# A graph layer on one core: order of the edge work, the updates between the stages, norms and split parts of the node stage

**Profile.** How to read it: one execution, slowest core, us unless ns; L and a number is a source line. 1 busy time by engine, 2 the same in 40 slices (tenths; PEclk the granted TensorE clock), 3 DMA queues, 4 the chain that set the end, 5 groups by cost and what they waited for, 6 DMA issues and landing times.

```text
span 1734.7 us, 31983 instructions
## 1 busy us (share of the span) xinstructions
PE 1676.0 (97%) x10006; PEld 1454.9 (84%) x10007; DVE 1426.1 (82%) x2865; ACT 1015.8 (59%) x1982; POOL 881.6 (51%) x801
## 2 busy tenths in 40 slices
PE   7999999999999999999999999999879999999995
PEld 5578888888888888888888888888668888888884
DVE  8878877778778777877787778777369999999996
ACT  1256666666666666666666666666335555555555
POOL 1027777777777777777777777777500000000000
PEclk9999999999999999999999999999989999999998
DMA  4447777667777776655555556565499988889862
GB/s 128 165 143 227 237 228 232 227 217 232 239 227 237 227 237 219 191 184 193 182 193 182 193 182 193 182 193 182 151 356 355 354 314 325 323 317 338 313 228 82
DMA packets 129683, 395.77 MB, mean 228 GB/s; under 512 B 21333, under 2 KB 54863, under 8 KB 129631
## 3 DMA queue, kind: packets, MB, share of 16 engines
q1 hardware_dynamic: 84959, 278.93, 49.5%
q0 software_dynamic: 37632, 109.25, 16.7%
q10 hardware_dynamic: 7040, 6.93, 1.1%
HBM read 247.95 MB, written 147.46 MB: 228 GB/s over the span
## 4 chain that ended last, share of the span: by engine, by line
PE 83%; DVE 8%; ACT 3%; issue 3%; DMA 2%; ACTq 0%; SPq 0%; DVEq 0%
PE ps L810 33%; PE ps L798 32%; PE ps L889 7%; PE ps L917 3%; DVE lows L1283 2%; DVE lows L1275 2%; PE ps L886 1%; PE ps L736 1%; PE ps L887 1%; DMA early<-binned_rows 1%; PE ps L744 1%; ACT late L659 1%; PE ps L754 1%; ACT early L659 1%; PE ps L755 1%
## 5 line engine op out<-in xcount | busy, mean ns | idle before, releaser
L520 POOL DMA_INDIRECT binned_rows<-late,at x784 | 877.2, 1119 | 360.8 <-issue 195.0
L810 PEld LDWEIGHTS ps<-w_va,lows 128*128 128x128 f32 x4704 | 585.2, 188 | 45.3 <-DVE late L1191 40.8
L810 PE MATMUL ps<-w_va,lows 128*128 128x264 f32 x4704 | 611.2, 286 | 2.0 <-DVE late L1191 2.0
L798 PE MATMUL ps<-lows,w_in 128*128 128x512 f32 x2352 | 580.7, 394 | 1.2 <-issue 1.2
L798 PEld LDWEIGHTS ps<-lows,w_in 128*128 128x128 f32 x2352 | 427.1, 187 | 91.8 <-issue 1.4
L1137 DVE TENSOR_TENSOR lows<-ps,lows 128x512 fp32r<-128x512 f32 x392 | 269.4, 687 | 90.9 <-ACT ps L577 89.1
L1191 DVE TENSOR_TENSOR late<-ps,late 128x512 f32<-128x512 f32 x392 | 252.5, 686 | 70.4 <-ACT late L590 70.4
L590 ACT ACTIVATE late<-kept,minus_base 128x32 f32<-128x32 f32 x196 | 63.5, 324 | 384.7 <-DVE kept L1180 384.7
L1131 DVE TENSOR_TENSOR lows<-early,lows 128x1024 fp32r<-128x1024 f32 x196 | 240.1, 1225 | 55.2 <-ACT lows L567 54.6
L575 ACT ACTIVATE lows<-ps,cols 128x512 fp32r<-128x512 f32 x392 | 266.9, 681 | 9.7 <-PE ps L798 3.7
L577 ACT ACTIVATE ps<-ps,cols 128x512 f32<-128x512 f32 x392 | 256.5, 654 | 0.0
(11 more groups left out here) (150 smaller groups left out, 1184.0 us busy)
## 6 DMA issues: line engine op xcount, KB each, us to landing
early<-binned_rows SPq DMA_DIRECT2D x147, 819.0 KB, 6.4
early<-in_edge_attr SPq DMA_DIRECT2D x196, 512.0 KB, 4.0
binned_rows<-late SPq DMA_DIRECT2D x49, 477.8 KB
binned_rows<-late,at POOLq DMA_INDIRECT x784
late<-in_x_cols SPq DMA_DIRECT2D x49, 128.0 KB, 2.6
x_update<-late SPq DMA_DIRECT2D x49, 128.0 KB, 2.6
late<-in_x SPq DMA_DIRECT2D x11, 512.0 KB, 5.5
late<-x_update SPq DMA_DIRECT2D x11, 512.0 KB, 6.7
```

What stands on the lines that cost most here:

```text
L520: pool.indirect_dma_start(rows, bass.IndirectOffsetOnAxis(ap=at[:, u, j:j + 1], axis=0), row[:, u, j, :], None, bounds_check=bound, oob_is ...
L798: last = pe.matmul(ps[:, 2 * u + m, :], w_in[b][:, k, m * P:(m + 1) * P], e_t[a][:, u, k, :], start=(k == 0 and a + b == 0), stop=(k == KC ...
L810: last = pe.matmul(ps[:, 4 + j, 0:VA], x_t[a][:, u, k, j * P:(j + 1) * P], w_va[b][:, k, :], start=(k == 0 and a + b == 0), stop=(k == KC ...
```

**Starting point.**

| what | value |
|---|---|
| time, median of 3 | 1737.72 us (1735.8 to 1737.73) |
| profiled execution, its span | 1736.59 us, 1734.7 us |
| busy in the span | PE 1676.0, DVE 1426.1, ACT 1015.8, POOL 881.6 us |
| 130 to 1240 us (edge loop) | PE busy 1105.40 of 1110, DVE 881.72, ACT 724.38 |
| 1477 to 1585.2 us (three node batches) | PE busy 106.04 of 108.2, DVE 105.39, ACT 59.39, DMA 0.89 at 323 GB/s |
| one batch of four bins | 36.08 us (1440.61 to 1476.71) |
| a whole part's sum on PE | 2.67 us (12 passes, L889) |
| statistics of four bins on DVE | 1.41 us (L1297) and 0.3 us (L1301) |
| eight transposes on PE | 1.04 us (L903) |

**Reference program.**

```python
h = relu(edge_attr @ W_v2e + b_v2e)            # 100000 x 256
v = h @ W_V + b_V
alpha = leaky_relu(sum_per_head((h @ W_K + b_K) * att_r), 0.2)
w = softmax of alpha over the edges of one node (seg = src)
out = segment_sum(v * w, seg) + att_r          # 6250 x 256
out = layernorm(out) * g0 + b0
out = layernorm(out + relu(out @ W_rff + b_rff)) * g1 + b1
upd = relu(concat(relu(out), x) @ W_upd + b_upd)
result = layernorm(x + upd)
```

**Change tried.**

- Edge loop: ScalarE and VectorE handle one half of the hidden block, then the edges' cut, then the other half (before: both halves, then the edges). The last block is computed for two row tiles instead of four.
- Between the stages: 16 products instead of 17 (one moves to the setup), their input loaded four at a time ahead of the end; ScalarE issues the stores; the sync queue waits for the stores only before the first load of node rows.
- First norm: the rows with gain and shift, which VectorE made from two row vectors, are now the transposed operand `y_t` turned back by TensorE and copied by ScalarE.
- Second and third norm: the mean comes from a sum that the operation before gives off, bin by bin; the variance is a sum of squares on ScalarE.
- Two of three parts are split instead of two of four. Most offsets are set anew.

```diff
-TAKE, MAKE_Y, ADD_ATT, STATS_Y = 3, 3, 7, 7
-ROOT_Y, SCALE_Y, NORM_Y, TURN_Y = 9, 9, 11, 11
-GAIN_Y, SHIFT_Y, Y_T, PRODUCT_1 = 11, 11, 14, 17
-MAKE_Z, STATS_Z, ROOT_Z, SCALE_Z, NORM_Z = 20, 22, 25, 25, 27
-TURN_Z, Z_T, PRODUCT_2, LOAD_X = 28, 32, 34, 24
-UPDATE, RESIDUE, STATS_R, ROOT_R, SCALE_R, NORM_R = 38, 38, 42, 43, 43, 47
+TAKE, MAKE_Y, ADD_ATT, STATS_Y = 3, 3, 5, 7
+ROOT_Y, SCALE_Y, NORM_Y, TURN_Y = 9, 9, 11, 12
+Y_T, PRODUCT_1, Y_BACK = 15, 18, 19
+MAKE_Z, SQUARE_Z, ROOT_Z, SCALE_Z, NORM_Z = 22, 23, 26, 26, 28
+TURN_Z, Z_T, PRODUCT_2, LOAD_X = 30, 33, 36, 24
+UPDATE, RESIDUE, SQUARE_R, ROOT_R, SCALE_R, NORM_R = 40, 40, 41, 44, 44, 46
...
-    x_first, x_sorting = 8, 24
+    x_first, x_sorting = 9, 24
...
-            return 2 * (n // 4) + n % 4 - 1 if n % 4 in (1, 2) else None
+            return 2 * (n // 3) + n % 3 - 1 if n % 3 else None
...
 sync:
-                for n in range(x_sorted, n_bin):
-                    load_x(n)
-                    store_x(n - 4)
-                for n in range(n_bin - 4, n_bin):
-                    store_x(n)
+                x_g = x_cols.rearrange("(b p) n -> p b n", p=P)
                 for u in range(R):
-                    sp.wait_ge(sent[u], 16 * T * (n_block // R))
+                    sp.wait_ge(e_low, n_block + (u - R + 1))
+                    sp.dma_start(x_gap[:, u, :, :], x_g[:, x_sorted + 4 * u:x_sorted + 4 * u + 4, :])\
+                      .then_inc(xg_here[u], 16)
+                for u in range(R):
+                    sp.wait_ge(sent[u], 16 * (T * (n_block // R) - (T - last_tiles - 1 if u == R - 1 else 0)))
...
 scalar, edge loop:
                     for u in range(R):
-                        hidden_high(R * t + (u + 1), (u + 1) % R)
+                        hidden_high(R * t + (u + 1), (u + 1) % R, (0,))
                         edges_high(R * t + (u + 3), (u + 3) % R, 16 * t + (16 if u < 1 else 32))
+                        hidden_high(R * t + (u + 1), (u + 1) % R, (1,))
                         row_ends(t, u)
                         weights(t, u)
...
 vector, edge loop:
-                        hidden_low(R * t + (u + 1), (u + 1) % R)
+                        hidden_low(R * t + (u + 1), (u + 1) % R, (0,))
                         edges_low(R * t + (u + 3), (u + 3) % R)
                         scores(t, u, first and u == 0)
+                        hidden_low(R * t + (u + 1), (u + 1) % R, (1,))
                         weigh_values(t, u)
...
 scalar, node stage:
                     act.wait_ge(part_in[n % RING], 16 * (n // RING) + 16)
-                    if n >= 4:
-                        act.wait_ge(part_up, n - 3)
+                    if n >= 3:
+                        act.wait_ge(part_up, n - 2)
...
+                def square(of, n, w, aside):
                     act.wait_ge(var_made[w], n + 1)
+                    for b in range(sizes[n]):
+                        last = act.activation(aside[:, b, :], of[:, b, :], ACT.Square, bias=stats[:, w, b, 2:3],
+                                              accum_out=stats[:, w, b, 1:2])
+                    last.then_inc(squared[w], 1)
...
+                def take_back(n):
+                    m = sizes[n]
+                    act.wait_ge(y_back, n + 1)
+                    if n >= 2:
+                        act.wait_ge(z_read, n - 1)
+                    act.activation(y_res[n % 2][:, 0:m, :].rearrange("p b n -> p (b n)"),
+                                   ps[:, 6:8, :].rearrange("p a n -> p (a n)")[:, 0:m * D], ACT.Copy)\
+                       .then_inc(y_res_made, 1)
...
 tensor, between the stages and in the node stage:
-                pe.wait_ge(va_taken, 2 * n_block + 2)
-                for n in range(x_sorted, n_bin):
-                    update_x(n)
-                    if n == x_sorted + 2:
+                gap_update(x_sorted)
+                gap_update(x_sorted + 1)
+                values(1, n_block - 1, last_tiles + 1)
+                for n in range(x_sorted + 2, n_bin):
+                    gap_update(n)
+                    if n == x_sorted + 5:
                         peak(1)
...
+                def turn_back(n):
+                    pe.wait_ge(y_t_here, n + 1)
...
+                    for b in range(sizes[n]):
+                        for k in range(KC):
+                            a = b * D + k * P
+                            last = pe.transpose(ps[:, 6 + a // BANK, a % BANK:a % BANK + P],
+                                                y_t[:, b * KC + k, :], ident[:, :])
+                    last.then_inc(y_back, 1)
...
                     for n in due(at_, PRODUCT_1):
-                        pe.wait_ge(y_t_here, n + 1)
+                        turn_back(n)
                         if n:
                             pe.wait_ge(z_read, n)
                         product(y_t, w_rff, n, 4, 0, product1, at_)
...
 vector, node stage:
-                def gain(n):
...
-                def shift_y(n):
...
-                    vec.scalar_tensor_tensor(z[n % 2][:, 0:m, :], product_of(4, m), 0.0, y_res[n % 2][:, 0:m, :],
-                                             ALU.max, ALU.add).then_inc(z_read, 1)
+                    for b in range(m):
+                        last = vec.scalar_tensor_tensor(z[n % 2][:, b, :], product_of(4, m)[:, b, :], 0.0,
+                                                        y_res[n % 2][:, b, :], ALU.max, ALU.add,
+                                                        accum_out=stats[:, 1, b, 0:1])
+                    last.then_inc(z_read, 1)
+                    vec.wait_ge(z_read, n + 1)
+                    minus_mean(n, 1)
```

More of the change, by code:

```diff
@@ L90, in gnn_kernel @@
     digit = 1024
-    x_first, x_sorting = 8, 24
+    x_first, x_sorting = 9, 24
+    x_sorted = x_first + x_sorting
+    last_w = (last_tiles + 1) * P
+    assert last_tiles == 1 and n_bin - x_sorted == 4 * R
     assert 2 * x_sorting <= n_bin <= 64 and n_row < digit * digit
@@ L348, in gnn_kernel, with returned_before @@
         n_at = n_part + NORM_R + 1
+        def returned_before(n, after):
+            at_ = GROUPS * bins_of(n)[1] + after
+            product_2_before = sum(GROUPS * bins_of(m)[1] + PRODUCT_2 <= at_ for m in range(n_batch))
+            back_before = sum(GROUPS * bins_of(m)[1] + PRODUCT_1 < at_ for m in range(n_batch))
+            return product_2_before, back_before
         def turned_before(n, after):
@@ L393, in _ @@
                             load_block(b, b)
+                for n in range(x_sorted - 4, x_sorted):
+                    store_x(n)
                 def fill_rows(r0, r1):
@@ L459, in load_nodes, with updates_stored @@
                     sp.dma_start(xu[n % 2][:, 0:b1 - b0, :], xu_by_bin[:, b0:b1, :]).then_inc(xu_here[n % 2], 16)
-                for u in range(4):
-                    sp.wait_ge(xt_stored[u], 16 * ((n_bin + 3 - u) // 4))
+                def updates_stored():
+                    for u in range(4):
+                        sp.wait_ge(xt_stored[u], 16 * ((n_bin + 3 - u) // 4))
                 with sp.If(far > 0):
+                    updates_stored()
                     sp.wait_ge(steps_made, 1)
@@ L480, in _ @@
                         for n in due(at_, LOAD_X):
+                            if n == 0:
+                                updates_stored()
                             load_nodes(n)
@@ L512, in _, with send @@
                 pool.reg_mov(bound, n_row - 1)
-                def send(t, u):
+                def send(t, u, tiles=T):
                     pool.wait_ge(row_meta, R * t + (u + 1))
@@ L518, in send @@
                     pool.reg_add(bound, limit, 1)
-                    for j in range(T):
+                    for j in range(tiles):
                         pool.indirect_dma_start(
@@ L528, in _ @@
                 pool.wait_ge(filled, 16 * (n_bin // 2 * 2 + 4))
-                with pool.Fori(FILLED_AT // R, n_block // R) as t:
+                with pool.Fori(FILLED_AT // R, n_block // R - 1) as t:
                     for u in range(R):
                         send(t, u)
+                for u in range(R):
+                    send(n_block // R - 1, u, T if u < R - 1 else last_tiles + 1)
             @block.scalar
@@ L564, in edges_high, with hidden_high @@
                     act.wait_ge(e_here[u], here)
-                    if not isinstance(n, int) or n:
-                        act.wait_ge(x_up, KC * n)
+                    if not isinstance(n, int) or n >= 2:
+                        act.wait_ge(x_up, KC * n + KC)
                     act.activation(e_t[0][:, u % 2, :, :], e_in[:, u, :, :], ACT.Copy).then_inc(e_high, 1)
[L569 to L573, removed]
+                def hidden_high(n, u, halves=(0, 1), w=BLOCK):
+                    if halves[0] == 0:
+                        act.wait_ge(va_up, n + 1)
+                    for k in halves:
+                        to = ps[:, 2 * (u % 2) + k, 0:w]
                         act.wait_ge(x_up, KC * n + (2 * KC + k + 1))
```

(85 more changed lines are left out.)

94 lines of the change are left out of this document (46 added, 48 removed).

**After the run.** Slower: a run takes 1.8% more time than it did.

The kernel takes 1768.51 us (1766.05 to 1771.52, four runs) where it took 1737.72; the ratio is 1.018, interval 1.0159 to 1.0202. It became slower by some 31 us; 1711 us had been forecast.

What follows compares the result with a forecast made beforehand. TensorE was taken to bind the edge loop, VectorE and TensorE together the bin stretch. From 1737.7 us, minus 17 at the turn, plus 1 for setup, minus 10 in the bins: 1711 us, range 1699 to 1723.

Steps and rivals of the forecast that it cites:

- per batch TensorE saves 2.4 and pays 1.0, VectorE gains 1.1, so 0.8 to 0.9 us are won: Bin stretch: cheaper split parts against more transposes, less VectorE work; 0.8 to 0.9 us over 11 batches, 9 to 10 us.
- ScalarE has room: Bin stretch: ScalarE gets some 8 us of 36 more per batch and was said to have room for it.
- the edge loop's order gives nothing, since TensorE is idle for 2.0 us: Edge loop: TensorE binds, idle 2.0 and 1.2 us over all blocks; reordering ScalarE's and VectorE's work only fills slack, gives nothing.
- strongest way to the other side: Edge loop: second low half between scores and weighing releases value banks 0.2 us later per block; 195 blocks cost 39 us.
- the turn between the stages gives 17 us, less 1 for an update in the setup: Between edge loop and bins: loads no longer wait for stores, TensorE starts 17 us earlier; setup update gives back about 1.
- The shorter last block, put at nothing: Edge loop's end: two row tiles instead of four save TensorE 3.0 us, but GpSimd's sends run on anyway.

**Why the prediction was wrong.**

**The outcome.** In the node stage 147 parts, three to a bin of 128 nodes, are summed by TensorE behind one-hot rows from VectorE; a split part also needs a high part from ScalarE and then a low part from VectorE, a whole part neither. Node work on batches of four bins runs between them. The kernel went from 1737.7 to 1768.5 us. Up to the first sum of the node stage it was 30.0 us ahead (1236.41 against 1266.44 us); then the summing of the parts took 465.0 us instead of 415.0, and what follows the last whole part (the drain of the last batches) 67.4 instead of 53.3. The main cause is that splitting two of three parts instead of two of four put more work on the chain ScalarE, VectorE, TensorE, tied by few slots and by program order: with only that pattern put back the kernel took 1737.5 us, 31 us less. The second cause is the variances by squares on ScalarE: taking them back as well gave 1721.7 us, some 15 us less.

**Step "per batch TensorE saves 2.4 and pays 1.0, VectorE gains 1.1, so 0.8 to 0.9 us are won": wrong, and this decided it.** A batch took 41.6 us on average (second products at 1451.52 and, five batches on, 1659.57 us) where it took 36.08, with VectorE busy 82% and TensorE 88% of the window from 1300 to 1650 us. From these shares VectorE's work per batch is estimated at 34.2 us (before 35.0) and ScalarE's at 26.4 (before 19.5), near the forecast of 1.1 less and some 8 more. TensorE's is 36.5 (before 35.3), not 1.4 less: its passes took longer, 308 ns instead of 287 in those over high parts, at a granted clock of 0.93. What failed is the step from these sums to time: adding busy times says how long a batch takes only if the engines can run apart. Before, the pattern had two whole parts, 5.3 us of TensorE, behind each pair of split ones; VectorE only needed to deliver a one-hot tile of 0.95 us for each, and used the rest for node work. After, one whole part (2.67 us) stands there, and behind it again two lows of 1.80 us and two highs of 1.53 us. High and low slots are two, so a high part may start only when the part three before it has been summed. A burst of node work in VectorE's or ScalarE's program can then reach TensorE: update and residue, 2.9 us, with a one-hot tile of 0.96 between two lows, left TensorE waiting 3.34 us.

**How far the tying was shown.** In the kernel after, moving five kinds of node work by one part gave 9 us (1759.3) and a fourth slot for one-hot rows with a third for high and low parts 10 us (1758.1). Letting ScalarE read the transposes later cost 27 us alone (1795.7). The three together gave 29 us (1739.6), within 2 us of what putting the pattern back gave, with all the work of the change still done. So the amount of work alone doesn't force the 31 us: slots and order together gave back as much. Whether they gave back the pattern's own cost is not shown, since the three weren't run with two of four parts split and might have gained there too. Nor can the share of each be told, since they don't add up. In the kernel before it was the amount: the new pattern alone took 1767.2 us there, with VectorE busy for 347 of 350 us and TensorE's clock at 1.00. So a loss of this size needs no fall of the clock; what the fall to 0.93 cost in the kernel after wasn't separated.

**Step "ScalarE has room": wrong, by some 15 us.** A mean share of busy time isn't room at the right place. The four squares of a batch hold ScalarE for 2.0 us in front of high parts that are due. At the end of the kernel, where nothing overlaps, squares stand on the chain that ended last. With two of four parts split, putting the variances back on VectorE shortened the parts by 7.7 us and the drain by 7.8.

**Remainder.** Without the squares and with the old pattern the parts still took 422.2 us and the drain 60.6, 14.5 us more than before together. TensorE's eight transposes per batch for the turned back rows (0.87 us for eight when packed, 12 to 13 batches) would explain 10 or 11 of it; this is an estimate, not run by itself, and the cause stays open. With two of four parts split and the rows made by VectorE again the kernel took 1775.9 us; its trace has VectorE waiting behind ScalarE's squares and norm (19.5 us from 1400 to 1640), so it measured an order besides the price.

**Step "the edge loop's order gives nothing, since TensorE is idle for 2.0 us": wrong, by 18 us to the good.** The kernel before with only that order took 1719.3 us, and 16 of the 18 us were won by the first sum of the node stage. A block took 5.79 us before (619.68 to 712.29 us, 16 blocks) and 5.71 after (600.03 to 622.86, four). The waits of the weight loads showed it: 40.4 us in 169 waits, behind VectorE's weighing, and none in that trace with the new order. This is that row of the kernel before, 130 to 1210 us (who waited for whom, us in total, times, longest; L810 is the values' product, L1191 the weighing):

```profile
PEld ps L810 <- DVE late L1191: 40.4, 169, 0.4
```

A wait of 0.24 us of the load went with 0.08 us per block, and the row of the matmuls hid it: in the loop these passes start every 0.12 us and are listed with 0.28, so their listed ends cover a gap of 0.08 us. The Trainium skill, Perfetto Trace Analysis, section on the Tensor Engine instruction, says of them: the end of a matmul in the profile is an estimate from its size, not an observation; the 0.28 us here agree. The forecast's strongest way to the other side was here too: the later low half would release the value banks, which TensorE writes its values' product to, 0.2 us later per block and cost 39 us. It did not occur; the waits for these banks went away.

**Step "the turn between the stages gives 17 us, less 1 for an update in the setup": right in mechanism, 14 measured.** With the loop's new order alone the first sum came at 1250.47 us, 16.0 of the 30.0 us; the rest of the change brought it to 1236.41, 14.1 more. The loads of the parts did start 17.2 us earlier (1227.71 against 1244.95), as forecast, with the updates loaded ahead and the stores off the path. But TensorE did not follow at once: its first one-hot rows were ready at 1233.65 us, and the trace shows nothing that it waited for in the 2.8 us from there to its start. The shorter last block, put at nothing, wasn't run by itself.

**The sum.** Forecast were 16 us won before the node stage and 10 in it. Measured, in the two traces, were 30.0 won before it, 16 of them from the loop where nothing was forecast, and 64.1 lost in it.

**What to carry to other kernels.**

Where two engines with in-order programs are both nearly full, do not add up busy times: walk one period of the program and ask, at each pair of dependent tiles, what else stands between them on each engine, and how many slots allow how much lead. Work moved to an engine with idle time costs nothing only if it doesn't stand in front of something that a full engine needs. Waits of weight loads belong to TensorE's account even when the matmul row shows none. A place offset tried alone can mislead: the same shift cost 27 us alone and was part of a set that gave 29.

**What the runs showed of the hardware.**

A wait of TensorE of 3.34 us cost more than its length. Behind it, from 1468 to 1470 us, the granted clock was 0.50, the lower level (1.2 of 2.4 GHz): passes of 264 columns came every 0.22 us instead of 0.12, so the next split part took 1.2 us longer. From 1471 us on, with TensorE busy since the wait, the clock was 1.00 again. After the wait of 2.07 us that ended at 1447.15 the passes kept their 0.12 us. Both stretches of the kernel after (columns: window, length, busy of PE, PEld, DVE, ACT, POOL, granted clock, DMA share, GB/s):

```profile
1445.00:1450.00 5.00, 2.93 (x19) 2.70 (x19) 3.74 (x4) 5.00 (x15) 0.00 (x0) 1.00 1.03 400
...
1465.00:1470.00 5.00, 3.07 (x14) 3.00 (x15) 5.00 (x6) 2.73 (x7) 0.00 (x0) 0.71 0.72 297
```

The mean granted clock of the window 1300 to 1650 us was 0.93 in the kernel after, 0.99 with the split pattern put back, 1.00 before, and 1.00 in the kernel before with only the new pattern, where TensorE's waits for low parts were up to 3.1 us long. The Trainium skill, TensorE: Matmul & The Clock Gate, section on what's actually happening, tells this as a clock that is throttled by default and released by activity; this trace agrees, with 0.50 behind the idle time and 1.00 once TensorE had been busy again.

A sum given off by an operation is a second instruction. In the kernel after, VectorE's accumulator read took 0.08 us behind each bin's sum and ScalarE's 0.19 us behind each bin's squares:

```profile
1462.88 0.08 DVE L1466 DVE_READ_ACCUMULATOR late<-late 128x1 f32 x1
...
1464.65 0.19 ACT L702 ACTIVATION_READ_ACCUMULATOR late<-late,stats 128x1 f32 x1
```

On VectorE four operations of one bin with sums took 1.48 us in the drain, against 1.23 us for one operation over four bins: cutting it was cheap. On ScalarE four squares with their sums took 2.0 us, against 1.41 us for VectorE's statistics of four bins and 0.3 for putting them together.
